# One fp32 attention-value group issued in two parts per step, and an output copy moved up by one exponential

**Profiler page.** One profiled execution on the slowest core, in us unless ns is written; L12 is line 12 of the kernel. 1 busy time (PEld: TensorE's weight loads), 2 busy tenths in 40 slices (PEclk: granted clock), 3 DMA queues, 4 the chain that ended last, 5 costly groups with the idle time before them and its releaser, 6 DMA issues. The chain is left out here.

```text
span 1590.8 us, 21509 instructions
## 1 busy us (share of the span) xinstructions
PE 1342.5 (84%) x7475; PEld 756.8 (48%) x7475; DVE 1237.8 (78%) x1907; ACT 978.1 (61%) x1834; POOL 613.1 (39%) x642
## 2 busy tenths in 40 slices
PE   5788888889888988888889999999999988509970
PEld 4122222222222222222258888888898978507750
DVE  5887888788887888889757977977968656538964
ACT  2147887788787888888765555555554564315642
POOL 4423001310024000333445655655665534743562
PEclk8569999999999999999999999999999998759995
DMA  3110122223220321200000000000000030123116
GB/s 115 56 38 13 53 61 64 64 62 106 64 64 9 97 62 62 62 21 2 1 1 0 1 1 1 1 1 1 1 1 1 1 111 29 60 79 94 40 44 160
DMA packets 74029, 67.72 MB, mean 43 GB/s; under 512 B 8706, under 2 KB 65506, under 8 KB 73538
## 3 DMA queue, kind: packets, MB, share of 16 engines
q1 hardware_dynamic: 68497, 56.46, 12.3%
q0 software_dynamic: 4096, 8.92, 1.6%
q10 hardware_dynamic: 1329, 0.98, 0.2%
HBM read 35.01 MB, written 30.93 MB: 41 GB/s over the span
## 5 line engine op out<-in xcount | busy, mean ns | idle before, releaser
L500 DVE TENSOR_REDUCE row_max<-psum 128x1 f32<-128x1024 f32 x512 | 603.2, 1219 | 107.4 <-PE psum L493 96.0
L793 ACT ACTIVATE prob<-psum 128x512 f32<-128x512 f32 x1024 | 532.4, 610 | 150.4 <-PE psum L1125 150.0
L493 PE MATMUL psum<-k_ops,q_ops 48*128 48x512 bf16 x1024 | 350.3, 404 | 11.7 <-DVE row_max L500 9.0
L1125 PE MATMUL psum<-q_ops,k_ops 51*128 51x512 bf16 x1024 | 305.3, 387 | 48.7 <-ACT prob L793 33.0
L113 POOL TENSOR_TENSOR act_low<-acts,act_high 128x512 fp32r<-128x512 f32 (+1 forms) x200 | 260.8, 1304 | 200.1 <-ACT act_high L1405 200.0
L1156 PE MATMUL psum<-prob,v_ops 128*32 128x512 f32 x2048 | 275.2, 609 | 23.0 <-ACT oT L757 22.3
L1125 PEld LDWEIGHTS psum<-q_ops,k_ops 51*128 51x128 bf16 x1024 | 74.6, 94 | 370.3 <-ACT prob L793 267.9
L1399 ACT ACTIVATE gated<-psum 128x512 f32<-128x512 f32 (+1 forms) x200 | 119.4, 597 | 167.1 <-PE psum L109 165.4
L1500 DVE TENSOR_TENSOR prod<-gated,psum 128x512 f32<-128x512 f32 x176 | 120.7, 686 | 71.5 <-PE psum L109 42.6
L1405 ACT ACTIVATE act_high<-acts 128x512 fp32r<-128x512 f32 (+1 forms) x200 | 125.0, 625 | 36.6 <-DVE acts L1503 36.2
L1503 DVE TENSOR_TENSOR acts<-prod,psum 128x512 f32<-128x512 f32 x176 | 120.9, 687 | 6.1
(11 more groups left out here) (349 smaller groups left out, 2224.2 us busy)
## 6 DMA issues: line engine op xcount, KB each, us to landing
slots<-zeros SPq DMA_DIRECT2D x16, 576.0 KB, 6.7
slots_raw<-slots SPq DMA_DIRECT2D x8, 576.0 KB, 7.7
choice_outs<-zeros SPq DMA_DIRECT2D x8, 512.0 KB, 8.4
expert_raw<-in_w_dram SPq DMA_DIRECT2D x16, 256.0 KB, 5.5
got<-choice_outs SPq DMA_DIRECT2D x8, 512.0 KB, 7.2
k_ops<-k_parts SPq DMA_DIRECT2D x31, 96.0 KB
q_ops<-q_parts SPq DMA_DIRECT2D x31, 96.0 KB
q_parts<-partq SPq DMA_DIRECT2D x18, 128.0 KB
```

The source lines that it names most:

```text
L493: last = pe.matmul(wide_bank(m)[:, c, :], q_ops[u % BUFFERS][rows, p, n * P:(n + 1) * P], k_ops[u % BUFFERS][rows, p, c * BANK:(c + 1) * B ...
L500: dve.tensor_reduce(rows[:, column(i):column(i) + 1], wide_bank(m).rearrange("p a n -> p (a n)"), axis=AX, op=ALU.max).then_inc(S["a_freed ...
L793: act.activation(prob[k % PROBS][:, h, :], ps[:, score_bank(use), :], ACT.Exp).then_inc(S["a_exp"], 1)
L1125: pe.matmul(ps[:, score_bank(use), :], k_ops[u % BUFFERS][rows, p, n * P:(n + 1) * P], q_ops[u % BUFFERS][rows, p, c * BANK:(c + 1) * BANK ...
```

**Old kernel.**

| what | value |
|---|---|
| time, median of 3 | 1593.37 us (1591.3 to 1593.73) |
| profiled execution | 1592.61 us |
| its span | 1590.8 us |
| TensorE busy | 1342.5 us (84%) |
| VectorE busy | 1237.8 us (78%) |
| ScalarE busy | 978.1 us (61%) |
| score exponentials (L793), all 1,024 | 532.4 us busy |
| score exponentials (L793) that lie in 300 to 700 us | 577 |

**Task.**

```python
q = (x @ Wq.T).reshape(b, s, n, d).transpose(0, 2, 1, 3)   # n = 16, d = 8, s = 1024
k = (x @ Wk.T).reshape(b, s, n, d).transpose(0, 2, 1, 3)
v = (x @ Wv.T).reshape(b, s, n, d).transpose(0, 2, 1, 3)
score = jnp.einsum('bnqd,bnkd->bnqk', q, k)
prob = jax.nn.softmax(score, axis=-1)
attn = jnp.einsum('bnqk,bnkd->bnqd', prob, v)
```

**Modification.** In all but every eighth step, the value products of step k-2 are issued in two parts: heads 0 and 1 between the second and the third score of step k, heads 2 and 3 where all four stood before. The step that opens a new block of eight (and so waits for the copy of the output bank) keeps all four at its end. The copy of the output bank moves from behind the second exponential of its step to behind the first.

```diff
-                            if h == 1 and block_at(k, COPY) is not None:
+                            if h == 0 and block_at(k, COPY) is not None:
                                 copy_out(block_at(k, COPY))
...
-                    def values(k):
+                    def values(k, heads=range(GH)):
 
                         u, s = divmod(k, STEPS)
-                        pe.wait_ge(S["a_exp"], bank_use(k, GH - 1) + 1)
-                        if s == 0:
-                            pe.wait_ge(S["a_v_ops"], u + 1)
-                        if s % NT == 0 and k:
-                            pe.wait_ge(S["a_oT"], k // NT)
-                        for h in range(GH):
+                        if heads[0] == 0:
+                            pe.wait_ge(S["a_exp"], bank_use(k, GH - 1) + 1)
+                            if s == 0:
+                                pe.wait_ge(S["a_v_ops"], u + 1)
+                            if s % NT == 0 and k:
+                                pe.wait_ge(S["a_oT"], k // NT)
+                        for h in heads:
                             last = pe.matmul(ps[h * QUAD:(h + 1) * QUAD, OUT, :], v_ops[u % 2][:, s % NT, h, :],
                                              prob[k % PROBS][:, h, :], start=(s % NT == 0), stop=(s % NT == NT - 1))
-                        last.then_inc(S["a_pv"], 1)
+                        if heads[-1] == GH - 1:
+                            last.then_inc(S["a_pv"], 1)
...
+                        between = k > 1 and (k - 2) % NT != 0
                         for h in range(GH):
+                            if h == 2 and between:
+                                values(k - 2, range(PAIR))
                             scores(k, h)
...
                         if k > 1:
-                            values(k - 2)
+                            values(k - 2, range(PAIR if between else 0, GH))
```

**Forecast.** VectorE paced plain steps before; the split makes TensorE the pace. Mean step: 2.18 + 7/8 x 1.10 = 3.14, plus waits 3.22 us against 2.77; 256 steps at 0.45 give +115 us: 1706 us, range 1660 to 1742.

**Outcome.** New time over old: 1.0706, so slower.

The kernel after takes 1706.76 us (median of 4, 1705.56 to 1711.45) against 1592.62 us for the kernel before beside it: 1.0706 times as long, 95% interval 1.0677 to 1.0735, or about 114 us more. The profiled execution has a span of 1703.8 us, 113.0 more than before.

A forecast was written before the change was run, and what follows sets the result against it.

The forecast's parts named there:

- two heads beside each other hold TensorE as long as four do: Value products in the attention loop: two heads were expected to take the full microsecond, so the split pays it twice.
- the count of records in one block: Value block before: eight records, two per fp32 product, all lie in 1.07 us, so four heads run side by side.
- a lone fp32 product of 1.13 us: Elsewhere in the trace: seven products over 512 columns took 7.9 us, 1.13 each, as long as four heads' block.
- a plain step: Attention loop after the change: TensorE alone needs 3.08 us, 1.10 more; beyond the spare time, +0.62 us per plain step.
- the mean step: All kinds of loop step averaged: 2.77 us before, 3.22 after, 0.45 us more in each of 256 steps.
- the earlier copy: Output copy in one of eight steps, started one exponential (0.52 us) sooner: at most 32 x 0.5 = 16 us gained.
- that spare time (0.48 us): TensorE in a plain step before: needs 1.98 us, so about 0.48 spare ahead of the fourth score, eaten by the split.
- who paced the plain step before: Attention loop before: VectorE named the pace, two reductions of 1.22 us making 2.44 of a 2.46 us step.
- the other side: Value blocks: two heads take half of four's time, TensorE stays at 1.98 us, copy brings 16: about 1577 us; faster 6%.

**Why the prediction was right, and the step in it that was not.**

**The main cause: two heads beside each other hold TensorE as long as four do.** The values of a step are four fp32 products, each 32 columns of the array wide, over 512 queries. Issued together, all four last 1.07 us. The change issues them in two pairs with two scores between, and each pair lasts 1.05 us. So the value work of TensorE nearly doubled (union of its records 275.2 to 506.8 us) with not one product more. The run that kept the two blocks and their places but cut them by queries, four heads over 256 each, settles it: from the start of a block to the next score it took 0.57 us, where a pair of heads takes 0.99 and four whole heads took 1.00, and the kernel took 1540.8 us, against 1706.8 with pairs of heads. The prediction had read this from the count of records in one block and from a lone fp32 product of 1.13 us in another place of the trace.

This is what the Trainium skill, "TensorE: Matmul & The Clock Gate", section "Part 3: Packing small matmuls — row/col tiling", leads one to expect: it models the span of products packed into the array as the time of one plus about 4 ns for each further tile, which would be about 0.01 us for two further heads (an estimate from the page's figure). The trace agrees in kind: four heads take 0.02 us longer than two.

**The size.** The prediction put a plain step (one without a copy or an extra product) at twice the distance of two scores and twice a block of values with the way into it, 3.08 us; it is 3.04. It put the mean step at 3.22 us, up 0.45; it is 3.21, up 0.43 by the count of exponentials. 256 steps at 0.45 gave +115 us, or 1708, which the prediction wrote as 1706; the kernel lost 114, and the stretch of the exponentials grew by 112.7. That the total came within 1 us of 1706.8 is partly luck: the plain step alone was 0.04 us too long, which over 222 steps is 9 us, and the other terms made up for it.

**Much of the added work hid in waits.** The values are cut in 222 of the 256 steps. There a second block of 0.31 + 0.99 us, less the 0.22 that a score would have taken in its place, adds 240 us of TensorE time. Only 113 reached the end. TensorE had waited near half a microsecond in a plain step for ScalarE, 222 x 0.48 = 107 us as an estimate, and the earlier copy gave back some 14. The prediction counted that spare time (0.48 us) and took it off.

**The earlier copy** of the output bank was forecast to give at most 16 us inside the sum. Alone it gave 13 us (1580.9 against 1593.9), and put back into its old place it cost the changed kernel 13.6 us (1720.4 against 1706.8). The wait for it was 0.68 us in a copy step and is 0.19 with the change; the 0.49 between them is the distance of two exponentials. The values wait for a copy in 31 steps, where the prediction counted 32.

**The step that failed: who paced the plain step before.** The prediction said VectorE, since two reductions of 1.22 us make 2.44, next to a step of 2.46. That was a coincidence of sums. Records of VectorE overlap a little: in the kernel before, reductions start at 411.33, 412.64, 413.78 and 415.09, as its timeline shows in narrow windows:

```profile
411.33 1.22 DVE L500 TENSOR_REDUCE row_max<-psum 128x1 f32<-128x1024 f32 x1
...
412.64 1.23 DVE L500 TENSOR_REDUCE row_max<-psum 128x1 f32<-128x1024 f32 x1
...
413.78 1.22 DVE L500 TENSOR_REDUCE row_max<-psum 128x1 f32<-128x1024 f32 x1
...
415.09 1.23 DVE L500 TENSOR_REDUCE row_max<-psum 128x1 f32<-128x1024 f32 x1
```

The second reduction of a step starts 1.14 us after the first (412.64 to 413.78), but the next step's first only 1.31 after that: VectorE needs about 2.27 us and waits for the rest. What fits the 2.46 us is a loop through the three score banks, in which the fourth score of a step has to wait until ScalarE has read the first. The first exponential of the step that starts at 409.51, on ScalarE's timeline of the kernel before, and in the step after it the loading of the fourth score's weights, which waits for an exponential:

```profile
410.00 0.60 ACT L793 ACTIVATE prob<-psum 128x512 f32<-128x512 f32 x1 [0.39 <-PE psum L1125]
```

```profile
413.10 0.09 PEld L1125 LDWEIGHTS psum<-q_ops,k_ops 51*128 51x128 bf16 x1 [0.41 <-ACT prob L793]
```

The first score starts at 409.51; its exponential starts at 410.00 and ends at 410.60, the fourth score, which needs its bank, starts at 410.65, the values at 410.97 and the next first score at 411.97. That is 0.49 + 0.60 + 0.05 + 0.32 + 1.00 = 2.46 us, each link waiting for the one before. The runs bear it out: with the same two reductions in a step, the step took 2.39 us with all four heads in one block between the second and the third score, and 2.22 with two blocks of four heads over 256 queries each, both below the 2.44 that VectorE was said to need. This mistake did not touch the forecast of a loss, as TensorE's 3.08 us lay above either pace. It did spoil the price of the other side: if two heads had taken half of the time of four, the prediction gave 1577 us, and the run whose blocks really took about half (0.57 us, by the cut along the queries), with the earlier copy, took 1541.

**The place of the block was not the trouble.** Values between the second and the third score are good for this kernel: in one block of four heads the kernel took 1555.9 us, against 1580.9 with the earlier copy alone and the values left at the end. Its plain step goes through the same loop, only that the exponential in it is now that of the third score, which starts at 434.58:

```profile
435.00 2.06 ACT L793 ACTIVATE prob<-psum 128x512 f32<-128x512 f32 x4 [0.33 <-PE psum L1125]
```

From there 0.60 us pass to the end of that exponential, 0.05 to the score that needs its bank (435.65), 0.32 to the values and 1.00 to the next third score: 0.42 + 0.60 + 0.05 + 0.32 + 1.00 = 2.39 us. Against the 2.46 of before only the first link is shorter, 0.42 instead of 0.49 us. The kernel after has the same difference within one step: the exponential of a third score (426.34) starts 0.42 us behind its score, that of a first score (427.86) 0.48:

```profile
426.76 1.09 ACT L793 ACTIVATE prob<-psum 128x512 f32<-128x512 f32 x2 [0.37 <-PE psum L1125]
...
428.34 1.09 ACT L793 ACTIVATE prob<-psum 128x512 f32<-128x512 f32 x2 [0.49 <-PE psum L1125]
```

In the program ScalarE has one more semaphore to wait for ahead of the first exponential of each step (that the buffer it will write is free); that this is what costs the 0.07 us is argued, as no run takes it away. Over 222 steps 0.07 us are some 16 of the 25 us; where the rest comes from was not measured.

**What to carry to other kernels.**

Cut packed products along what streams, not along what stands side by side: two of four column tiles cost the time of four, while all four over half the columns cost 0.57 us where 1.00 had been. Before splitting a block, look for how long its group lasts as a whole against one record of it. And when two durations add up to the period, check the starts of their records before naming that engine the pace; a loop through a short ring of banks can have the same length.

**What the runs showed of the hardware.**

Going from the paired 51-row scores to the values and back seems to have a price that does not depend on the length of the block. A block of 512 queries took 0.31 + 0.99 us from the last score to the next, one of 256 took 0.31 + 0.57. Halving the queries saved 0.42 us, so if the time grows evenly with the queries, 512 of them take about 0.84. Then 1.30 - 0.84 - 0.22 (the distance of two scores) leaves about 0.24 us, an estimate, for the two changes and whatever else is fixed in a block. The Trainium skill, "TensorEngine Tiling (Array Packing)", section "Key Properties", says that a change of the tiling mode drains the engine; these 0.24 us agree with that, though no run here takes the changes apart or tells them from a fixed cost of the block itself. Even with that price paid twice a step, the kernel with two short blocks was the fastest measured (1540.8 us).

VectorE's reductions of 1,024 values, 1.22 us each in their records, followed each other every 1.13 to 1.14 us when it had work waiting.
